# Value products, out-projections and where they stand among the steps of a fused attention kernel

### Which function is being tuned?

```python
x = x + _L0_attn_ref(_layernorm(x), W_qkv, W_out)      # 32 query heads, 16 key/value heads, D = 64, ALiBi, causal
x = x + _L0_ffn_ref(_layernorm(x), w_gate, w_up, w_down)
x = x + _L1_attn_ref(_layernorm(x), Wq, Wk, Wv, Wo, bo)  # 16 heads, D = 64, causal
x = x + _L1_ffn_ref(_layernorm(x), gate_w, w1, b1, w2, b2)

# each attention, per head
scores = q @ k.T / sqrt(64) (+ bias);  scores = where(causal, scores, -inf)
attn = softmax(scores);  out = attn @ v            # then all heads side by side
return out @ W_out
```

### What was edited?

Only the steps change in which three kinds of work stand; every instruction keeps its operands. In steps named by `t`, the tile whose scores are made:

| | before | after |
|---|---|---|
| narrow group, key tiles 0 and 1 | `t = 7` | `t = 7` |
| narrow group, key tiles 2 and 3 | `t = 1` | `t = 2`, behind the projections |
| wide group, tiles at `t = 3, 4, 5, 6` | (0,1) (2,3) (4,5) (6,7) | (0,1) (2) (3,4) (5,6,7) |
| out-projection of the narrow group | `t = 2` | `t = 0` of the next unit |
| out-projection of the wide group | `t = 0` of the next unit | `t = 0` of the next unit |

Later key tiles of a group are narrower under the causal mask: in the wide group tile 4 has 512 query columns, tiles 5, 6 and 7 have 384, 256 and 128; in the narrow group tiles 2 and 3 have 256 and 128.

```diff
     def values_due(self, s):
         e = s - LAG - 4
         q, part = e // 4, e % 4
-        if not 0 <= q < self.n // 4 or (q % 2 == 0 and part % 2):
+        if not 0 <= q < self.n // 4:
             return None, ()
-        return q, (2 * part, 2 * part + 1) if q % 2 else (part, part + 1)
+        if q % 2:
+            return q, (range(0, 2), range(2, 3), range(3, 5), range(5, 8))[part]
+        return (None, ()) if part in (1, 2) else (q, (0, 1) if part == 0 else (2, 3))

     def outed(self, s):
-        for late in (7, 9):
-            q = (s - LAG - late) // 4
-            if 0 <= q < self.n // 4 and s == 4 * q + LAG + late and late == (9 if q % 2 else 7):
-                return q
-        return None
+        u, late = divmod(s - LAG - 5, QT)
+        return (2 * u - 2, 2 * u - 1) if late == 0 and 1 <= u <= self.units else ()
...
-            if (q := self.outed(s)) is not None:
+            for q in self.outed(s):
```

### What did one profiled run look like?

The page is one execution under the profiler, slowest core; times in us unless marked ns, Lnnn a source line. Parts: engine busy times, 40 slices in busy tenths (PEclk is TensorE's granted clock), DMA queues, the critical chain, the costliest instruction groups (busy, mean ns, idle before and its releaser), DMA issues. The chain is left out here.

```text
span 1585.8 us, 39035 instructions
## 1 busy us (share of the span) xinstructions
PE 1456.6 (92%) x14462; PEld 956.5 (60%) x14462; DVE 1136.3 (72%) x3007; ACT 1091.9 (69%) x2610; POOL 617.1 (39%) x868
## 2 busy tenths in 40 slices
PE   5899999999999999999999996877999999999993
PEld 4566666666666666666666664555666666666652
DVE  5677777777777777777777775356777777777763
ACT  4777777777777777777777775246777777777753
POOL 2344444444444444444444432013444444444430
PEclk9999999999999999999999998979999999999995
DMA  1000000000000000000000000000000000000000
GB/s 50 5 2 7 7 2 7 7 1 7 7 2 7 7 7 2 7 7 2 7 7 1 4 2 16 7 17 5 1 7 7 2 6 7 2 7 3 1 2 28
DMA packets 19440, 10.99 MB, mean 7 GB/s; under 512 B 7849, under 2 KB 18994, under 8 KB 19250
## 3 DMA queue, kind: packets, MB, share of 16 engines
q1 hardware_dynamic: 19250, 8.47, 2.0%
HBM read 7.41 MB, written 1.05 MB: 5 GB/s over the span
## 5 line engine op out<-in xcount | busy, mean ns | idle before, releaser
L398 POOL TENSOR_SCALAR a_prob<-a_prob,a_recip 128x128 f32<-128x128 f32 (+7 forms) x768 | 567.5, 752 | 846.9 <-DVE a_recip L605 846.9
L528 ACT ACTIVATE a_prob<-a_prob,a_neg_max 128x128 f32<-128x128 f32 (+7 forms) x768 | 593.3, 773 | 167.0 <-DVE a_neg_max L585 160.9
L585 DVE CUSTOM_DVE_ANT_0 a_prob<-scores,a_rel 128x128 f32<-128x128 f32 (+7 forms) x768 | 550.0, 754 | 139.8 <-PE scores L445 134.1
L476 PE MATMUL O<-a_PT,a_V 128*64 128x512 f32 (+3 forms) x2304 | 433.8, 498 | 0.0
L461 PE MATMUL TP<-ident,a_prob 64*128 64x64 f32 x4616 | 367.6, 231 | 14.1 <-ACT a_PT L537 7.9
L461 PEld LDWEIGHTS TP<-ident,a_prob 64*128 64x128 f32 x4616 | 278.7, 138 | 162.9 <-issue 121.5
L445 PE MATMUL scores<-a_Kh,a_Qh 64*128 64x512 f32 (+3 forms) x1152 | 277.2, 391 | 30.0 <-DVE a_neg_max L585 27.1
L596 DVE COPY a_PT<-TP 128x512 f32<-128x512 f32 (+3 forms) x384 | 211.4, 551 | 61.6 <-PE TP L461 61.6
L537 ACT ACTIVATE a_PT<-TP 128x512 f32<-128x512 f32 (+3 forms) x385 | 188.5, 490 | 96.0 <-PE TP L461 51.8
L461 PE MATMUL PJ<-ident,a_prob 64*128 64x64 f32 x2296 | 237.5, 231 | 8.6 <-ACT a_PT L537 3.9
L476 PEld LDWEIGHTS O<-a_PT,a_V 128*64 128x64 f32 x2304 | 140.2, 136 | 171.4 <-issue 124.5
(11 more groups left out here) (137 smaller groups left out, 1376.8 us busy)
## 6 DMA issues: line engine op xcount, KB each, us to landing
x<-L_attn_inputs SPq DMA_DIRECT2D x4, 256.0 KB, 4.3
a_raw<-L_attn_W_qkv SPq DMA_DIRECT2D x16, 64.0 KB, 2.0
a_raw<-L_attn_W_qkv SPq DMA_DIRECT2D x32, 32.0 KB, 1.9
a_w_o<-L_attn_W_out SPq DMA_DIRECT2D x16, 64.0 KB, 1.8
out<-x SPq DMA_DIRECT2D x1, 1024.0 KB, 6.0
a_wv<-L_attn_W_qkv SPq DMA_DIRECT2D x1, 512.0 KB, 6.2
a_wv<-L_attn_Wv SPq DMA_DIRECT2D x1, 512.0 KB, 3.7
a_raw<-L_attn_Wq SPq DMA_DIRECT2D x8, 64.0 KB, 2.2
```

Source lines behind the costliest of these rows:

```text
L398: nc.gpsimd.tensor_scalar(p, p, self.recip[:, h, e % 4:e % 4 + 1], 0.0, ALU.mult, ALU.add)\
L476: mm = nc.tensor.matmul(core.O[h * D:(h + 1) * D, lo:512], self.V[:, b * QT + k, j * D:(j + 1) * D], self.PT[g][:, h, k, lo:512], start=(k ...
L528: nc.scalar.activation(p[:, 0:nk], p[:, 0:nk], ACT.Exp, bias=self.neg_max[:, h, e % 4:e % 4 + 1], scale=-1.0, accum_out=self.row_sum[:, h, ...
L585: nc.vector.tensor_tensor_reduce(out=self.prob[h][s % 4][:, 0:nk], in0=core.S[h][:, 0:nk], in1=self.rel[:, SEQ - nk:SEQ], scale=-slope / 8 ...
```

### What were the times without the change?

| | before |
|---|---|
| median of 3 runs | 1588.3 us (1584.54 to 1594.88) |
| the profiled execution | 1587.68 us, span 1585.8 us |
| PE busy | 1456.6 us, 92% of the span |
| DVE busy | 1136.3 us, 72% |
| ACT busy | 1091.9 us, 69% |
| POOL busy | 617.1 us, 39% |
| granted clock, mean | 0.976 |

### What was expected?

The prediction took TensorE to bound both attention layers: 0.8 + 0.35 - 0.5 = 0.65 us per pass, times 48 is 31 us, discounted for overlap to 27, so 1588 + 27 = 1615 us, between 1594 and 1630.

### Did it help?

The edit cost 2.6% of the run time.

| | before | after |
|---|---|---|
| median | 1586.42 us (4 runs) | 1629.32 us (4 runs, 1625.61 to 1632.63) |
| ratio | | 1.0262 (95% interval 1.0236 to 1.0288) |
| profiled execution, span | 1585.8 us | 1630.7 us |
| PE busy | 1456.6 us, 92% | 1500.6 us, 92% |
| granted clock, mean | 0.976 | 0.969 |

A forecast was written before the change was run, and what follows sets the result against it.

The forecast's parts named there:

- The kernel is bound by TensorE, and only its stalls change.: Both attention layers: PE busy 28.15 of 29.00 us, same work moved, so time changes only by PE's stalls, times 48.
- The net per pass: Whole pass: 0.8 us lost at tiles 0 to 2, 0.35 lost at tile 4, 0.5 gained at tile 6; 0.65 us slower.
- Tile 6's extra values hide the wait for the maximum of tile 6: Scores 7, second head: 384 more value columns should save about 0.5 us of a stall of about 0.7 us.
- Tile 4 opens a new stall ahead of scores 5: Scores 5 comes earlier, at 604.98, but the second head's max is ready only at 605.33: some 0.35 us of new stall.
- the other side: Strongest contrary case: reciprocal's delay hidden, only tile 7's stall shrinks, 0.3 us times 48 off, 1574 us; faster by over 1%: 0.06.
- the hidden delay: In the 1574 us case, the reciprocal's delay behind the second out-projection at tile 0 is hidden.
- Tile 7's transposes wait for GpSimd, and TensorE, which comes earlier by 0.80 us, idles.: Tile 1: second-head transposes start right behind GpSimd's scaling; PE arrives earlier by the 0.80 us of values that left, and idles.
- The second out-projection delays that scaling.: Tile 0: projections, split and reciprocal go back by 0.92 us, moving tile 7's second-head transposes from 623.80 to about 624.72.
- The second out-projection costs only its work.: Tile 0: the second out-projection pushes the projections back by its 0.92 us, from 618.13 to 619.05.
- The total: Whole kernel: 1588 + 27 = 1615 us, between 1594 and 1630; slower by over 1% given 0.76.

The follow-up runs named there:

- the earlier move: Changed kernel with tile 7's reciprocal issued early, and besides ScalarE's move of tile 6's second chunk ahead of the split a_Qh at step 1: 1610.01 us, measured once.

### Why the prediction held, and where a step of it missed

The main cause of the slowdown (1586.42 to 1629.32 us): the narrow group's products with key tiles 2 and 3, 0.80 us of TensorE work, were taken out of the place between the transposes of tiles 6 and 7. That step took 2.93 us before and 2.93 us after, because its end is set by GpSimd's scaling of tile 7. So the 0.80 us turned into idle time in each pass of 29.43 us, while the same products lengthened the step they went to. With these products alone put back the kernel took 1585.9 us, as fast as before the change. (The pair moved by itself, on the kernel before, was not run.)

Point by point (step `t` runs from the first score matmul of tile `t` to that of the next tile):

- **The kernel is bound by TensorE, and only its stalls change.** Right. The work per pass is the same, and the pass went from 28.73 to 29.43 us. (The prediction read 28.9 us for the pass before.)
- **The net per pass: 0.65 us forecast, 0.70 us measured.** Nearly right, as errors that partly cancel: tiles 0 to 2 cost 0.98 us (0.8 forecast), tiles 4 to 7 gave 0.28 us (0.15 forecast).
- **Tile 6's extra values hide the wait for the maximum of tile 6.** Right, and mis-sized: 0.5 us forecast, 0.64 us measured (step 7 from 4.84 to 4.20 us).
- **Tile 4 opens a new stall ahead of scores 5.** Right: 0.35 us forecast, 0.37 us measured. Step 5 grew by 0.58 us, of which 0.21 us are values, which take 1.87 us there in place of 1.66, start to start. (The key tile that left tile 4 was worth 0.87 us, the prediction had 0.93.) Both together are a gain: the wide group's shift alone made the kernel before 1574.53 us, ratio 0.9909 (0.9882 to 0.9937), and undoing it in the changed kernel made that slower, 1638.8 us. The prediction's 1574 us for the other side is met by this run, but as one part of the change, and not by the hidden delay that it supposed.
- **Tile 7's transposes wait for GpSimd, and TensorE, which comes earlier by 0.80 us, idles.** Right. In the changed kernel the scaling ends at 641.70 and the second head's transposes start at 641.75; before the change it was 623.74 and 623.80. What the prediction did not have is a second limit close behind, the ring of three PSUM banks: tile 7's second transpose needs the bank that ScalarE empties of tile 6's second chunk, a move of 0.49 us. With the reciprocal issued early, GpSimd was done 0.85 us ahead (628.93 against 629.78), PE idled 0.66 us for ScalarE's bank, and the step took 2.59 us in place of 2.93; the kernel took 1610.85 us. So a faster way to the scaling gives back only 0.34 us of the 0.80 us, and the ring holds the other 0.46. More banks alone were not run; an estimate from these rows is that they would give nothing, as the second head can't start ahead of GpSimd's end.
- **The second out-projection delays that scaling.** It does, but it delays TensorE by as much, so it made no stall at that step: moved alone it left step 1 at 2.92 us and cost 0.16 us in a pass (1596.5 us, ratio 1.0055, 1.0039 to 1.0071).
- **The second out-projection costs only its work.** Wrong by 0.16 us (0.92 us forecast, 1.08 us measured): put right behind the first, it waits for its bank, which ScalarE is still emptying.
- **The total: 1615 us forecast, 1629 us measured.** Wrong in two terms. The sum was 31 us and was cut to 27 us for overlaps that did not come; the 42 full passes alone gave 30 us. And the clock was left out. Of the 45 us between the two profiled spans, 8 lie in places where the granted clock was at its lower level for longer than before: 1.2, 1.5 and 1.5 us in three steps, and 3.9 us in the first pass of the second attention, which took 26.09 us in place of 22.19. Another 3.2 us lie ahead of the first scores, which came at 52.8 us in this execution and between 49.1 and 49.9 in all other profiled ones, and the last 4 us behind the last scores. The measured 1629.32 us lies 0.7 us inside the upper bound of 1630 us, so that the range held is in part luck.

The Trainium skill says ("Perfetto Trace Analysis", Optimizing Tensor Performance, Matmuls) that independent matmul groups should rotate through different PSUM banks, so that emptying one overlaps the next group's matmuls. This trace agrees: a chunk of transposes takes two of the three banks and about 0.4 us, emptying one takes 0.49 us, and ScalarE's move was hidden with 0.80 us of other work in between (over at 623.21, TensorE there at 623.33) and not hidden without it.

### What carries over to other kernels?

Work that fills the time in which another engine gets the next operands ready is not free to move. Look, for each step, at when its last operand is there and when the bank that comes next is emptied, and leave other TensorE work in front of both. A step that keeps its length when work leaves it has another chain under it; find that chain before moving, and expect more than one, since taking away the one that ends last (GpSimd's here) gives back only the distance to the next (0.34 of 0.80 us). Judge the parts of a bundled change apart: here one part was worth 0.9%, one cost 0.6%, and one cost the 2.7% that hid both.

### What did the runs show of the hardware?

The granted clock fell to half in the middle of the steady passes of the changed kernel, while PE counted as busy:

```profile
907.92:911.33 3.41, 3.41 (x21) 2.57 (x21) 1.82 (x6) 2.10 (x6) 0.00 (x0) 0.50 0.00 0
```

A granted clock of 0.50 is the lower of the two levels, 1.2 GHz against 2.4. Right ahead of it lay the step in which TensorE waits for tile 7, with no idle time above 0.3 us in any PE row, and the step that held the fall took 5.56 us in place of 4.03. The same happened once more, in a pass of the second attention (from 1522.31). The Trainium skill ("TensorE: Matmul & The Clock Gate", A second HAM failure mode: psum-queue depth-cycling) tells of a kernel in which TensorE pauses briefly between groups of matmuls while it cycles through PSUM banks, and its clock swings between the two levels; this trace fits that in part, as 40 of the 42 full passes had the same stall and no fall.

Over the profiled runs, one of each kernel: that with the wide shift undone, with the full stall of 0.80 us, also had a fall in its steady passes. The kernel before and those with the products put back, with the early reciprocal (with and without the earlier move), with the wide shift alone and with the out-projection alone had none there. That the stall makes these falls is likely, and not shown.

The lower clock at the start of the second attention is another matter. It lasted 3.4 us in the kernel before, 13.7 us in the changed one and 20.5 us (in two stretches) in that with the wide shift alone, where the first pass took 27.65 us in place of 22.19, though none of the moved work stands in it. What sets its length stays open.
